# A selective scan with an expert layer behind it: new steps for all pieces of the other stages, the skip product first in the PSUM sums, one convolution tap on VectorE, and the dt row spread once

### What does this kernel compute?

```python
xz = einsum('bld,pd->blp', norm(x) * norm_w + norm_b, in_proj_w)   # 256 -> 2 * 512
xi, z = xz[..., :512], xz[..., 512:]
xc = silu(conv_of_4_taps(xi, conv_w) + conv_b)            # each channel by itself
xp = einsum('bli,pi->blp', xc, x_proj_w)                  # 512 -> 1 + 16 + 16
delta = softplus(xp[..., :1] * dt_w[:, 0] + dt_b)         # one number of a token, spread over 512 channels
Bp, Cp = xp[..., 1:17], xp[..., 17:]
# over the tokens t, for each channel d and state n:
h = exp(delta * A) * h + delta * Bp * xc
y = sum over n of h * Cp  +  xc * D_skip
x = layernorm(2 * x + einsum('bli,di->bld', y * silu(z), out_proj_w))
x = layernorm(x + experts(x))                             # router, top 2 of 8, capacity 640, gelu
```

### What does the change do?

Every piece gets its step from two tables, one for all sections but the last and one for the last, and `unit_order` follows the tables. The product with D_skip is moved from steps 8 to 11 to steps 6 and 7 and opens the sums of y, and the first five sums of a section are made at steps 9 and 10. The convolution's last tap, the one of the token itself, leaves TensorE: VectorE multiplies and adds it while it takes the other three out of PSUM; the copy on ScalarE is gone, and its bias goes into the silu, which becomes four instructions. The dt row is spread over 128 partitions by one matmul instead of four, and the weight and the bias of each channel are applied by ScalarE and VectorE where they read it. The decay ring has 8 places instead of 7 and runs 6 steps ahead instead of 5.

```diff
-XP = 2 + 2 * NST
+XP = 1 + 2 * NST
...
-RD, LEAD = 7, 5
+RD, LEAD = 8, 6
...
+PLAN = {
+    "xi": [0, 1, 2, 3, 3, 4, 5, 5], "skip": [6, 6, 7, 7], "x1T": [7, 11], "ygT": [12, 12, 13, 13],
+    "conv": [14, 15, 16, 17, 19, 19, 20, 21, 22, 23, 24, 25], "rt": [26],
+    "out": [27, 28, 29, 30, 32, 33, 35, 35], "cnt": [31], "xp": [34, 37, 38, 39], "dt": [41], "xpT": [43],
+    "z": [45, 46, 47, 49, 49, 50, 54, 55], "dxT": [52, 52, 53, 54], "xnT": [60, 62], "take_xnT": [0, 0],
+    "halo": [0], "take_xi": [1, 2, 8, 8], "take_x1T": [9, 12], "take_ygT": [13, 13, 13, 17], "rstd1": [20],
+    "norm": [20, 23, 25, 25], "silu": [26], "gate_exps": [29], "take_xp": [40], "abs": [42, 42, 43, 43],
+    "soft": [43, 43, 45, 45], "take_xpT": [47], "rstd2": [39], "x1": [58, 59, 62, 63],
+    "take_dxT": [54, 55, 55, 57], "gate": [6, 6, 6, 6], "stats1": [13, 15, 16, 17], "tap": [18, 20, 24, 26],
+    "choose": [27, 28, 29, 30], "place": [33, 34], "residual": [29, 31, 34, 36], "relu": [45, 46, 46, 46],
+    "delta": [46, 47, 48, 49], "take_z": [46, 51, 52, 61], "shift1": [17], "gate_inputs": [28], "gates": [34],
+    "dispatch": [34, 36, 36, 38, 41, 41, 50, 50], "dx": [45, 47, 47, 48], "shift2": [39],
+}
+LAST_PLAN = {
+    "skip": [6, 6, 7, 7], "x1T": [1, 9], "ygT": [12, 12, 13, 15], "rt": [16], "cnt": [19],
+    "out": [18, 21, 22, 22, 24, 25, 26, 29], "x1T_b": [49, 49], "rt_b": [50], "cnt_b": [54],
+    "take_x1T": [9, 12], "take_ygT": [13, 13, 14, 16], "gate_exps": [18], "silu": [32], "rstd2": [36],
+    "x1": [45, 46, 47, 48], "take_x1T_b": [48, 48], "gate_exps_b": [55], "gate": [5, 5, 6, 6],
+    "choose": [18, 18, 18, 19], "place": [21, 21], "residual": [24, 25, 27, 32], "choose_b": [51, 52, 52, 53],
+    "place_b": [55, 57], "gate_inputs": [16], "gates": [22], "dispatch": [22, 22, 26, 26, 30, 34, 34, 36],
+    "shift2": [40], "gate_inputs_b": [53], "gates_b": [57], "dispatch_b": [59, 61, 63],
+}
+
+
+def due(c, k, name):
+
+    return [j for j, at in enumerate((LAST_PLAN if c == LAST else PLAN).get(name, ())) if at == k]
...
+def y_steps(c, k):
+
+    now = STEPS * c + k
+    if k < LAG:
+        return [now - LAG] if c else []
+    if k < LAG + 3:
+        return []
+    if k == LAG + 3:
+        return [STEPS * c, STEPS * c + 1, STEPS * c + 2]
+    if k == LAG + 4:
+        return [STEPS * c + 3, STEPS * c + 4]
+    return [now - LAG]
...
-            def take_conv(f, g):
-                wait_filled(act, "conv", f, g)
-                act.activation(xc[:, g, :], bank_of("conv", f, g), ACT.Identity, bias=cb_sb[:, g:g + 1])\
-                    .then_inc(emptied_by("conv", f, g), 1)
-
             def silu_xc(f):
-                for g in range(2):
-                    wait_emptied(act, "conv", f, 2 + g)
-                act.activation(xc[:, :, :], xc[:, :, :], ACT.Silu).then_inc(xc_done, 1)
+                for g in range(DG):
+                    wait_emptied(act, "conv", f, g)
+                    act.activation(xc[:, g, :], xc[:, g, :], ACT.Silu, bias=cb_sb[:, g:g + 1]).then_inc(xc_done, 1)
...
-                act.activation(bt[:, :], bank_of("xp", f)[0:XP, :], ACT.Identity, bias=ident[0:XP, 0:1])\
+                act.activation(bt[:, :], bank_of("xp", f)[0:XP, :], ACT.Copy)\
...
             def soft_abs(f, g):
-                wait_filled(act, "dt", f, g)
-                act.activation(soft[:, g, 0:SEC], bank_of("dt", f, g), ACT.Abs).then_inc(abs_done, 1)
+                wait_filled(act, "dt", f)
+                act.activation(soft[:, g, 0:SEC], bank_of("dt", f), ACT.Abs, bias=dtb_sb[:, g:g + 1],
+                               scale=dtw_sb[:, g:g + 1]).then_inc(abs_done, 1)
...
-                c, g, j = k // STEPS, k % DG, k // 2
-                if k % STEPS == 0:
-                    least(pe, gated, QT * c)
+                g, j = k % DG, k // 2
                 if k % 2 == 0:
                     pe.wait_ge(ch_done, j + 1)
                 for i in range(QT):
                     mm = pe.matmul(y_ps[i][:, g * P:(g + 1) * P], ch[:, j % RC, k % 2, tcol(i)], ident[:, :],
-                                   is_transpose=True, start=(k % STEPS == 0), stop=(k % STEPS >= STEPS - DG),
+                                   is_transpose=True, start=False, stop=(k % STEPS >= STEPS - DG),
                                    skip_group_check=True)
                 mm.then_inc(y_done, 1)
 
             def add_skip(c, i):
+
+                least(pe, gated, QT * (c - 1) + i + 1 if c else 0)
                 for g in range(DG):
                     pe.matmul(y_ps[i][:, g * P:(g + 1) * P], xc[:, g, tcol(i)], skip_diag[:, g, :],
-                              start=False, stop=False, skip_group_check=True)
+                              start=(g == 0), stop=False, skip_group_check=True)
...
-                mm = pe.matmul(bank, conv_diag[:, g, j, :], xi[:, g, j:j + SEC], start=(j == 0), stop=(j == TAPS - 1))
-                if j == TAPS - 1:
+                mm = pe.matmul(bank, conv_diag[:, g, j, :], xi[:, g, j:j + SEC], start=(j == 0), stop=(j == HALO - 1))
+                if j == HALO - 1:
                     mm.then_inc(filled, 1)
...
-            def project_dt(f, g):
-                bank = open_bank("dt", f, g)
+            def spread_dt(f):
+
+                bank = open_bank("dt", f)
                 wait_emptied(pe, "xp", f)
-                pe.matmul(bank, dt_sb[:, g * P:(g + 1) * P], bt[0:2, :], start=True, stop=True).then_inc(filled, 1)
+                pe.matmul(bank, ones_row[:, :], bt[0:1, :], start=True, stop=True).then_inc(filled, 1)
...
+                    for j in y_steps(c, k):
+                        add_y(j)
+                    if f < NSEC:
+                        for j in due(c, k, "xi"):
+                            project_xi(f, j // 2, j % 2)
...
+            def add_tap(f, g):
+                wait_filled(dve, "conv", f, g)
+                dve.scalar_tensor_tensor(out=xc[:, g, :], in0=xi[:, g, HALO:], scalar=cw_sb[:, g, HALO:TAPS],
+                                         in1=bank_of("conv", f, g), op0=ALU.mult, op1=ALU.add)\
+                    .then_inc(emptied_by("conv", f, g), 1)
+
             def keep_relu(f, g):
-                wait_filled(dve, "dt", f, g)
-                dve.wait_ge(abs_done, DG * f + g + 1)
-                dve.tensor_scalar(delta[:, f % 2, g, :], bank_of("dt", f, g), 0.0, None, ALU.max)\
-                    .then_inc(emptied_by("dt", f, g), 1)
+
+                dve.wait_ge(abs_done, DG * (f + 1))
+                mm = dve.tensor_scalar(delta[:, f % 2, g, :], bank_of("dt", f), dtw_sb[:, g:g + 1],
+                                       minus_dtb[:, g:g + 1], ALU.mult, ALU.max)
+                if g == DG - 1:
+                    mm.then_inc(emptied_by("dt", f), 1)
 
             def make_delta(f, g):
-                wait_emptied(dve, "dt", f, g)
+                wait_emptied(dve, "dt", f)
                 dve.wait_ge(soft_ln, DG * f + g + 1)
-                dve.tensor_tensor(delta[:, f % 2, g, :], delta[:, f % 2, g, :], soft[:, g, 0:SEC], ALU.add)\
-                    .then_inc(delta_done, 1)
+                dve.scalar_tensor_tensor(out=delta[:, f % 2, g, :], in0=delta[:, f % 2, g, :],
+                                         scalar=dtb_sb[:, g:g + 1], in1=soft[:, g, 0:SEC],
+                                         op0=ALU.add, op1=ALU.add).then_inc(delta_done, 1)
...
```

More of the change, by code:

```diff
@@ L52, in unit_order @@
     order += [("xi", 0, g) for g in range(DG)] + [("conv", 0, g) for g in range(DG)]
-    order += [("xp", 0)] + [("dt", 0, g) for g in range(DG)] + [("xpT", 0)]
+    order += [("xp", 0), ("dt", 0), ("xpT", 0)]
     order += [("z", 0, i) for i in range(QT)] + [("dxT", 0, i) for i in range(QT)]
@@ L57, in unit_order @@
         f, b, r = c + 1, c - 1, c - 2
[L58 to L76, removed]
+        for k in range(STEPS):
+            if f < NSEC:
+                order += [("xi", f, j // 2) for j in due(c, k, "xi") if j % 2 == 1]
+            if r >= 0:
+                order += [("x1T", r, j) for j in due(c, k, "x1T")]
+            if b >= 0:
+                order += [("ygT", b, j) for j in due(c, k, "ygT")]
+            if f < NSEC:
+                order += [("conv", f, j // HALO) for j in due(c, k, "conv") if j % HALO == HALO - 1]
+            if r >= 0:
+                order += [("rt", r) for j in due(c, k, "rt")] + [("cnt", r) for j in due(c, k, "cnt")]
+            if b >= 0:
+                order += [("out", b, j // 2) for j in due(c, k, "out") if j % 2 == 1]
+            if f < NSEC:
+                order += [("xp", f) for j in due(c, k, "xp") if j == DG - 1]
+                order += [("dt", f) for j in due(c, k, "dt")] + [("xpT", f) for j in due(c, k, "xpT")]
+                order += [("dxT", f, j) for j in due(c, k, "dxT")]
+                order += [("z", f, j // 2) for j in due(c, k, "z") if j % 2 == 1]
+            if c + 2 < NSEC:
+                order += [("xnT", c + 2, j) for j in due(c, k, "xnT")]
+            if b >= 0:
```

(179 more changed lines are left out.)

174 lines of the change are left out of this document (44 added, 130 removed).

### Where does the old version spend its time?

One profiled execution on the slowest core, in us unless ns is written; L12 is line 12 of the kernel. 1 busy time (PEld: TensorE's weight loads), 2 busy tenths in 40 slices (PEclk: granted clock), 3 DMA queues, 4 the chain that ended last, 5 costly groups with the idle time before them and its releaser, 6 DMA issues. The chain is left out here.

```text
span 1445.2 us, 19478 instructions
## 1 busy us (share of the span) xinstructions
PE 1253.3 (87%) x7072; PEld 942.8 (65%) x7072; DVE 845.1 (58%) x1193; ACT 929.3 (64%) x1574; POOL 870.9 (60%) x554
## 2 busy tenths in 40 slices
PE   2879889899999998999998899889772999999991
PEld 1257567577656766766675676678662777777770
DVE  1157678678777778777777877879651111111114
ACT  2488878888988887897889788878821111111114
POOL 1058587677788779778877977988862122222223
PEclk9899799989999999998999999999885999999996
DMA  8100120102112111211211120141302033233317
GB/s 223 59 30 30 33 72 31 45 30 74 45 50 84 45 38 45 73 45 43 78 44 36 40 74 30 37 133 34 106 9 84 10 95 85 84 95 94 84 19 244
DMA packets 60228, 94.32 MB, mean 65 GB/s; under 512 B 8322, under 2 KB 46999, under 8 KB 60004
## 3 DMA queue, kind: packets, MB, share of 16 engines
q1 hardware_dynamic: 49860, 78.60, 16.8%
q0 software_dynamic: 10272, 14.47, 4.9%
HBM read 70.98 MB, written 27.63 MB: 68 GB/s over the span
## 5 line engine op out<-in xcount | busy, mean ns | idle before, releaser
L516 POOL TENSOR_TENSOR ch<-h,c_bc 128x1024 f32<-128x1024 f32 x256 | 610.2, 2385 | 200.5 <-DVE h L1193 185.5
L1193 DVE TENSOR_TENSOR_SCAN h<-decay,carry,banks 128x512 f32<-128x512 f32 x384 | 484.0, 1271 | 129.6 <-PE banks L911 98.2
L911 PEld LDWEIGHTS banks<-ident,uT 128*128 128x128 f32 x2048 | 250.2, 146 | 255.6 <-issue 167.1
L628 ACT ACTIVATE decay<-delta,nega 128x512 f32<-128x512 f32 x512 | 364.0, 715 | 57.8 <-DVE h L1193 56.3
L911 PE MATMUL banks<-ident,uT 128*128 128x128 f32 x2048 | 327.6, 284 | 62.0 <-DVE h L1193 40.5
L922 PE MATMUL banks<-ident,ch 128*128 128x128 f32 x2048 | 318.4, 281 | 9.5 <-POOL ch L516 5.8
L922 PEld LDWEIGHTS banks<-ident,ch 128*128 128x128 f32 x2048 | 250.8, 146 | 12.3 <-POOL ch L516 6.9
L888 ACT ACTIVATE hid<-banks,b_sb 128x640 f32<-128x640 f32 x64 | 50.8, 794 | 245.3 <-PE banks L1167 245.3
L609 POOL DMA_INDIRECT y_rows<-eo_w,gidx x40 | 61.9, 1547 | 241.3 <-DVE eo_w L1444 236.0
L1193 DVE TENSOR_TENSOR_SCAN h<-decay,banks 128x512 f32<-128x512 f32 x128 | 154.2, 1212 | 62.9 <-PE banks L911 48.2
L638 ACT ACTIVATE uT<-dxT_odd,bcT 128x512 f32<-128x512 f32 x224 | 153.2, 712 | 0.2
(11 more groups left out here) (141 smaller groups left out, 1384.3 us busy)
## 6 DMA issues: line engine op xcount, KB each, us to landing
c_bc<-c_rows SPq DMA_DIRECT2D x64, 512.0 KB, 3.7
w_even<-in_w_dram SPq DMA_DIRECT2D x8, 1024.0 KB, 8.7
w_odd<-in_w_dram SPq DMA_DIRECT2D x8, 1024.0 KB, 8.0
slot_rows<-rows POOLq DMA_DIRECT2D x1, 5160.0 KB
xg<-slot_rows SPq DMA_DIRECT2D x8, 645.0 KB, 4.3
x_in<-in_x_dram SPq DMA_DIRECT2D x8, 512.0 KB, 6.5
xb<-in_x_dram SPq DMA_DIRECT2D x8, 512.0 KB, 7.4
y_rows<-rows SPq DMA_DIRECT2D x8, 512.0 KB, 6.3
```

The costliest lines, as they stand in the source:

```text
L516: pool.tensor_tensor(ch[:, j % RC, :, :], h[:, k % RH:k % RH + 2, :], c_bc[:, q % RB, n % 2:n % 2 + 1, :].to_broadcast([P, 2, SEC]), ALU.m ...
L628: act.activation(decay[:, k % RD, :], delta[:, c % 2, g, :], ACT.Exp, scale=nega[:, n % NST, g:g + 1]).then_inc(decay_done, 1)
L911: mm = pe.transpose(u_ps[k % 2][:, tcol(i)], uT[:, n % 2, i, g * P:(g + 1) * P], ident[:, :])
L1193: dve.tensor_tensor_scan(h[:, k % RH, :], decay[:, k % RD, :], u_ps[k % 2], start, ALU.mult, ALU.add).then_inc(scans, 1)
```

### What were the times without the change?

| | |
|---|---|
| median of 3 runs | 1444.78 us (1442.53 to 1445.28) |
| the profiled execution | 1446.95 us, span 1445.2 us |
| PE busy | 1253.3 us, 87% of the span |
| ScalarE busy | 929.3 us, 64% |
| GpSimd busy | 870.9 us, 60% |
| VectorE busy | 845.1 us, 58% |
| from 1100 us to the end (experts) | PE 291.37, VectorE 59.23, ScalarE 66.61, GpSimd 80.47 us busy of 345 |

### Faster or slower?

Faster: a run takes 4.3% less time than it did.

The changed kernel takes 1382.28 us (median of 4 runs, 1379.82 to 1385.24) against 1445.03 us for the kernel before (median of 4, 1442.53 to 1446.03). The ratio is 0.9569, with a 95% interval of 0.9543 to 0.9595: 62.8 us, or 4.3%, faster. The forecast was 1392 us, with a range of 1370 to 1420.

What follows compares the result with a forecast made beforehand. The prediction took TensorE to bound the sections: 1444.8 us less 46 us of its matmuls and 7 us of its idle time gave 1392 us, with a range of 1370 to 1420 us.

Steps and rivals of the forecast that it cites:

- TensorE sets the pace, and 6.6 us less of it in seven sections are 46 us: Sections preparing a next one: TensorE loses four convolution matmuls at 0.86 us and three dt matmuls at 1.05 us each.
- The engines that take on work have room: Sections: VectorE's four taps at 0.674 us add 2.7 us each section; all other engines stay below TensorE's remaining 104 us.
- The new steps give back 7 us of TensorE's idle time in the sections: Sections: of 8 us idle each, new steps and deeper ring return 1 us net of new waits, 7 in all.
- The reading behind the term: Six sections from 300 us on: TensorE idles 38.6 us ahead of transposes, nearly all for the scan, 9.7 before dx transposes.
- That the new steps are only a small extra term: Sections: the new order counts only through returned idle time, 1 us a section, beside 46 us from TensorE's saved work.
- The last section was counted with hardly anything: Last section: no term of its own; the 46 us covers only the seven sections that prepare a next one.
- The preparation of the first section gives nothing: First section's preparation, running alone: shorter by a few matmuls and longer by as many taps, so nothing.
- The deeper decay ring: Sections: a ring one deeper helps the new steps return some of TensorE's idle time; no size of its own.
- the sum of 53 us: Whole kernel: 46 us from TensorE's saved matmuls and 7 us of its idle time, taken from 1444.8 us.
- its main term: Seven sections: TensorE's saved convolution and dt matmuls, 6.6 us each, 46 us in all.

### Why was the prediction right, and where its sum was not?

The main cause: TensorE bounds the sections, and it lost 6.4 us of matmuls in each, four of a convolution's sixteen and three of dt's four. With only these matmuls put back the new kernel took 1429.2 us instead of 1382.3: 46.9 us of the 62.8 us gained hang on TensorE's work. They do so only together with the new steps, as the same saving under the old steps gave 22.7 us.

- *TensorE sets the pace, and 6.6 us less of it in seven sections are 46 us.* Right. Six sections became 38.9 us shorter (742.61 to 703.73; 36.5 us from the same scan to the same scan, as one mark moved by a step) and the stretch ahead of them, with the first section, 7.2 us: 44 to 46 us. TensorE's busy time fell by 40.7 us in the six sections, its idle time rose by 1.9.
- *The engines that take on work have room.* Right in the result, but the prices were low. VectorE's taps took 0.734 us each (0.674 was forecast), and its busy time rose by 4.1 us a section instead of 2.7, since the sum for delta went from a mean of 1.13 to 1.63 us. That it now also adds the bias is not the reason, as the shortest of these sums went only from 0.66 to 0.72 us; in the new steps more of them begin while GpSimd multiplies, and these last until shortly after it ends (five of 32 for 2.78 to 2.98 us, where the longest before took 1.76).
- *The new steps give back 7 us of TensorE's idle time in the sections.* Wrong. Idle time in six sections was 53.9 us and is 55.8. The wait of the dx transposes for GpSimd (9.7 us) went, and of the stops behind ScalarE's silus, 20.3 us, 2.5 us are left; but the z projection now waits 17.1 us for VectorE to empty dt's bank, and the scan's transposes 8.0 us for GpSimd's part of uT. With TensorE's old work under the new steps the six sections took 742.11 us, the same as before. The reading behind the term was off too: the idle time ahead of the transposes was taken as nearly all for the scan, but in the 3.08 us before 522.61 us, which the profile puts down to the scan, the input from ScalarE came last, at 522.51 us.
- *That the new steps are only a small extra term* missed what they do: they keep TensorE's saving. With the saved work alone, under the old steps, the kernel took 1421.3 us, a gain of 22.7 us; the six sections were 25.0 us longer than in the final kernel, 15.5 us of it in the same matmuls at a lower mean clock (0.95 instead of 0.98) and 9.5 us in waits. In one place ScalarE was busy for 7.0 us with two table loads and the silus in steps where TensorE had no other piece; TensorE stood for 4.02 us, and the stretch of 6 us around its return has a granted clock of 0.50 (1.2 instead of 2.4 GHz). The kernel before has this stop too, of 3.08 us. In the new order TensorE has router and output pieces there, and goes on. Moving only this block from step 32 to step 30 under the old steps brought 1411.5 us, with a stop of 3.0 to 4.2 us still in each section; moving it back to step 32 in the final kernel brought 1395.2 us. So its step matters by some 10 us, but what the block costs in all, and what the single PSUM bank for dt and the other new steps add to the 25 us, stays open.
- *The last section was counted with hardly anything.* It gave 9.4 us from gate to gate (109.95 to 100.58), with no matmul less, and 11.8 us if the step by which its first mark moved is counted. GpSimd, busy for 92 us of it, is its busiest engine, and its waits for scans fell from 14.1 to 2.9 us. With the skip product moved to steps 6 and 7 alone it took 105.12 us, half of the 9.4 us; with the new steps and TensorE's old work it took 99.67 us, so all of it comes from the order.
- *The preparation of the first section gives nothing.* Wrong by 5.0 us: the first scan starts at 85.54 instead of 90.58 us. There no scan runs beside TensorE: the convolution took 10.47 instead of 13.90 us and dt 1.09 instead of 6.35 us, while the loads for the constants ended 3 us later and the convolution began 4.3 us later.
- The deeper decay ring, which the forecast counted among what gives idle time back, is worth nothing: with 7 places the new kernel took 1381.4 us.

So the sum of 53 us came out at 61.8 in the profile: 46 as forecast, nothing instead of 7, and 5.0, 9.4 and 1.3 us where hardly anything was counted. The time fell into the range, but the middle of the forecast was short by 10 us. The size of its main term held only because the pieces moved too, which the sum did not reckon with; in this it was lucky.

On a row where TensorE pauses and then runs slowly, the Trainium skill says in "TensorE: Matmul & The Clock Gate", section "HAM oscillation — how this bites in real kernels", that waits between bursts of matmuls make the clock fall, so that the next burst begins at the lower rate, and it advises an order that keeps the engine busy. The traces agree: 0.50 behind the 4.02 us stop, and a mean of 0.98 against 0.95 for the same matmuls in the other order.

### What carries over to other kernels?

Here work taken from the engine that sets the pace was worth its full length only when that engine found something to do in the steps that became shorter; price the saving from the pitch between its instructions, and then look for the step in which another engine is away for long (here a table load, silus, and a table load, 7 us) while the pacing engine has no piece of its own. Put pieces that need nothing from the absent engine into those steps. Look also at what the saving itself ties together: one bank for all four dt pieces is emptied by the last of them, and the pacing engine waits 17.1 us in six sections for it. Sections with other limits, such as the first preparation and the last section here, deserve a line of their own in the sum: they gave 14.4 of 61.8 us.

### What did the runs show of the hardware?

VectorE's sum for delta reads two operands from SBUF and takes between 0.72 and 2.98 us for the same 128x512 elements. The timeline of the kernel after, VectorE and then GpSimd:

```profile
517.69 2.80 DVE L1242 SCALAR_TENSOR_TENSOR delta<-delta,dtb_sb,xi 128x512 f32<-128x512 f32 x1
...
522.70 0.73 DVE L1242 SCALAR_TENSOR_TENSOR delta<-delta,dtb_sb,xi 128x512 f32<-128x512 f32 x1
...
515.24 4.69 POOL L568 TENSOR_TENSOR ch<-h,c_bc 128x1024 f32<-128x1024 f32 x2
520.57 1.28 POOL L546 TENSOR_TENSOR xi<-delta,xc 128x512 f32<-128x512 f32 x1 [0.64 <-DVE delta L1242]
522.86 2.79 POOL L568 TENSOR_TENSOR ch<-h,c_bc 128x1024 f32<-128x1024 f32 x1 [1.02 <-DVE h L1214]
...
531.21 2.37 POOL L568 TENSOR_TENSOR ch<-h,c_bc 128x1024 f32<-128x1024 f32 x1
```

The first, issued while GpSimd multiplies (until 519.93), ends at 520.49, 0.56 us after GpSimd does; the second begins while GpSimd is idle and takes 0.73 us, and the GpSimd product that begins 0.16 us behind it takes 2.79 us, where the one at 531.21 takes 2.37. The tap, with one operand from SBUF and one from PSUM, takes 0.71 to 0.75 us, although 28 of 32 begin while GpSimd multiplies. The Trainium skill says in "SBUF — State Buffer", section "SBUF: two separate sides", that a VectorE instruction with two SBUF inputs and a GpSimd instruction that reads SBUF exclude each other for their whole length; 2.80 against 0.73 us agrees.
